# A decoder layer with routed experts: key product in half-precision triples, expert weights split in place, mix from one difference

## The chip, the cores and the metric

The kernel runs on one core of a Trainium2 chip. The metric is the device time of one execution in microseconds, the median of several runs. The engines named below are TensorE (matrix products, PE in the profile, its weight loads PEld), VectorE (DVE), ScalarE (ACT), GpSimd (POOL) and SyncE (SP), whose queue issues most transfers.

## The reference, cut to what matters

```python
x = x + attn(layernorm(x)); x = x + wkv_scan(w, u, layernorm(x), ctx); x = x + ffn(layernorm(x))   # x: 16 x 128 x 256
# attn (RWKV block, one step of wkv):
h = layer_norm(x) * g1 + b1; hh = h shifted by one token
k, v, r = [(h * m + hh * (1 - m)) @ W.T for m, W in ((tm_mk, Wk), (tm_mv, Wv), (tm_mr, Wr))]
x = x + sigmoid(r) * wkv(k, v) @ Wo.T
h = layer_norm(x) * g2 + b2; hh = h shifted by one token
kk = (h * cm_mk + hh * (1 - cm_mk)) @ Wkey.T                  # 256 -> 1024
x = x + sigmoid((h * cm_mr + hh * (1 - cm_mr)) @ Wcr.T) * (silu(kk) @ Wval.T)
# ffn: 2 shared experts on all 2048 tokens, 8 routed experts, the best 2 of 8 for each token
out = sum over the token's experts of weight * (silu(x @ wg.T) * (x @ wu.T)) @ wd.T  + the shared experts   # 256 -> 640 -> 256
```

## The kernel before

The 16 sequences are worked on two at a time, as eight items of 256 tokens. An item passes four stages whose steps carry their letter: `t_` (first half of the attention block: statistics, normalise, transpose on TensorE, mix, products k, v, r, the output product `t_o`, and `t_x1`), `c_` (second half: `c_turn`, mix, `c_kk(0..3)` for the key product, `c_cr`, `c_kv`), `d_` (the scan over time on VectorE, the transposes of its result y `d_yT`, the normalised `xf`, its high and low half-precision parts and the router's logits) and `e_` (the shared experts in five steps p: `e_g(p)`, `e_u(p)`, `e_down(p)`). `r_` steps rank the experts of a pair of items and scatter its rows into a table `rows` in DRAM, one region for each expert; the table is filled with zeros first (32 stores, `zero_rows`).

After the eight items come 39 blocks of up to 128 rows, each of one routed expert: `load_x` (a transposing load of rows), `gate_up`, SiLU and product, a split of h into high and low parts, a transposing transfer `turn_h` into `m_hT`, `down`, scaling (`take_y`), and a scatter-add into the output by GpSimd (`add_to_out`), each of which waits until the one before has landed. `down` of a block follows `gate_up` of the next but one. The first blocks are written out, the others are loops of six.

All expert products are done in half precision in triples: with x = xh + xl and w = wh + wl, the products xh wh, xl wh, xh wl are added up. The weights arrive as fp32 in 40 pieces of 128 x 960 (`load_raw`, four a expert, two buffers); ScalarE makes the high part (`p_hi`), VectorE the low part (`p_lo`). The shared experts' parts stay in `Ws`. The parts of routed experts go out to a DRAM tensor `pairs` (`store_pair`) and later come back into `W` (`load_weights`, `load_last_expert`), whose space is that of the stages' own buffers. The products of the t_ and c_ stages are in fp32, the key product among them.

The mix h * m + hh * (1 - m) is made by ScalarE and VectorE: for each of its five uses an item ScalarE reads the transposed, normalised values twice for each half of the channels (`parts`, lines 509 and 510), with gain and shift times m, and times 1 - m one token later; VectorE adds both (`mix`, line 760).

The order of every engine's steps in the eight items is written out by hand, step by step. `WARM` lists steps ahead of which TensorE does dummy products on `ones` while it waits; `BANK` gives the PSUM bank of each use.

## Time and profile before

| what | value |
|---|---|
| median of 3 runs | 644.56 us (643.38 to 644.92) |
| profiled execution | 645.49 us, its span 643.7 us |
| busy TensorE, VectorE, ScalarE, GpSimd | 590.7, 421.7, 378.8, 180.2 us |
| mean granted TensorE clock | 0.981 |
| DMA | 110.93 MB, of these 45.19 MB read from and 45.09 MB written to HBM |

The profile is of one execution. Matmuls are pipelined and their ends are modelled, so the time from one start to the next is the better measure of a run of them. An fp32 product appears as two records.

### The profile page before, as it was taken

The page shows a single profiled execution, that of the slowest core. Times are in us where ns is not written, and L with a number is a line of the kernel's source. Part 1 is how long each engine was busy: PE and PEld are TensorE (multiplying, and loading weights), DVE is VectorE, ACT ScalarE, POOL GpSimd, SP SyncE. Part 2 cuts the span into 40 slices and gives each one's busy share as a digit, 9 for nine tenths or more (in the row PEclk, how much of TensorE's full clock was granted, in tenths as well). Part 3 has the DMA queues.
Part 4 walks back from the last instruction along what each step waited for, and adds up shares of the span by engine and source line. Part 5 has one row for each costly group of instructions (what it writes and reads, how often), then busy time and mean ns, then how long its engine had stood idle before and what let it go on. Part 6 is the DMA issues. An engine that isn't in the chain of part 4 may idle for free. (4 is left out here: it accounts for less than half of the span.)

```text
span 643.7 us, 12939 instructions
## 1 busy us (share of the span) xinstructions
PE 590.7 (92%) x3909; PEld 457.2 (71%) x3910; DVE 421.7 (66%) x821; ACT 378.8 (59%) x646; POOL 180.2 (28%) x257
## 2 busy tenths in 40 slices
PE   6799889999999999999989887997999999999992
PEld 2477668888888888888978675854666665666661
DVE  3553697888889788878898797642545444545440
ACT  4796989978688877885984655321323333333320
POOL 3212343221633116310252012301232223322232
PEclk8999999999999999999999998998999999999996
DMA  6999622461254424384559969639877777777862
GB/s 216 400 413 391 262 80 63 132 178 37 85 156 156 152 83 146 132 299 148 188 197 308 347 221 310 216 83 169 121 121 118 111 120 113 119 119 119 121 104 38
DMA packets 126017, 110.93 MB, mean 172 GB/s; under 512 B 95504, under 2 KB 108688, under 8 KB 125584
## 3 DMA queue, kind: packets, MB, share of 16 engines
q1 hardware_dynamic: 118816, 100.85, 54.7%
q0 software_dynamic: 7152, 9.44, 9.0%
q8 instruction: 29, 0.48, 0.3%
q14 instruction: 20, 0.16, 0.1%
HBM read 45.19 MB, written 45.09 MB: 140 GB/s over the span
## 5 line engine op out<-in xcount | busy, mean ns | idle before, releaser
L1223 PE MATMUL psum<-xs,Ws 128*128 128x256 f16 x960 | 114.4, 275 | 8.6 <-DMA xs<-xrow 6.9
L1223 PEld LDWEIGHTS psum<-xs,Ws 128*128 128x128 f16 x960 | 94.4, 99 | 23.1 <-issue 4.8
L482 POOL DMA_INDIRECT out<-m_y,m_to x39 | 60.6, 1555 | 167.7 <-DMA out<-m_y,m_to 126.8
L1257 PE MATMUL psum<-W,m_x 128*128 x234 | 80.7, 345 | 7.8 <-issue 7.4
L1258 PE MATMUL psum<-W,m_x 128*128 x234 | 80.6, 345 | 0.0
L1259 PE MATMUL psum<-W,m_x 128*128 x234 | 80.4, 344 | 0.0
L1025 DVE TENSOR_TENSOR m_h<-m_sg,psum 128x512 f32<-128x512 f32 x39 | 26.8, 688 | 60.6 <-PE psum L1259 58.5
L1115 PE MATMUL psum<-c_mk_,aw_c 128*128 128x256 f32 x256 | 60.5, 382 | 1.6 <-DVE g_h L993 0.8
L671 ACT ACTIVATE m_sg<-psum 128x512 f32<-128x512 f32 x39 | 23.3, 597 | 62.6 <-PE psum L1259 62.6
L1257 PE MATMUL psum<-W,m_hT 128*128 x195 | 54.3, 279 | 5.9 <-DMA m_hT<-m_parts 5.9
L1122 PE MATMUL psum<-aw_c,c_st_ 128*128 128x256 f32 x256 | 58.0, 380 | 0.7 <-ACT c_st_ L581 0.7
L1249 PE MATMUL psum<-Ws,g_hi 128*128 128x256 f16 x320 | 55.5, 276 | 1.0 <-DVE g_lo L1001 1.0
L472 POOL DMA_INDIRECT rows<-xrow,r_ix x32 | 37.9, 1184 | 60.9 <-DVE xrow L955 40.7
L1259 PE MATMUL psum<-W,m_hT 128*128 x195 | 54.5, 279 | 0.0
L1258 PE MATMUL psum<-W,m_hT 128*128 x195 | 54.4, 279 | 0.0
L1115 PEld LDWEIGHTS psum<-c_mk_,aw_c 128*128 128x128 f32 x256 | 47.0, 190 | 8.9 <-issue 3.3
L1122 PEld LDWEIGHTS psum<-aw_c,c_st_ 128*128 128x128 f32 x256 | 47.5, 190 | 7.4 <-ACT c_st_ L581 1.4
L673 ACT ACTIVATE m_sg<-psum 128x128 f32<-128x128 f32 x39 | 10.8, 278 | 59.8 <-PE psum L1259 59.8
L1257 PEld LDWEIGHTS psum<-W,m_x 128*128 128x128 f16 x234 | 22.9, 98 | 30.4 <-issue 12.0
L1249 PE MATMUL psum<-Ws,g_lo 128*128 128x256 f16 x160 | 44.2, 276 | 0.0
L645 ACT ACTIVATE g_sg<-psum 128x512 f32<-128x512 f32 x40 | 24.0, 601 | 28.0 <-PE psum L1223 22.5
L1037 DVE TENSOR_SCALAR m_y<-psum,m_sum 128x256 f32<-128x256 f32 x39 | 18.9, 484 | 31.9 <-PE psum L1259 31.9
(215 smaller groups left out, 1233.8 us busy)
## 6 DMA issues: line engine op xcount, KB each, us to landing
raw<-expert_w SPq DMA_DIRECT2D x40, 480.0 KB, 4.2
rows<-zeros SPq DMA_DIRECT2D x32, 544.0 KB, 11.2
pairs<-pair SPq DMA_DIRECT2D x32, 480.0 KB, 4.8
W<-pairs SPq DMA_DIRECT2D x7, 1920.0 KB, 11.0
xin<-x SPq DMA_DIRECT2D x8, 256.0 KB, 3.4
xres<-x SPq DMA_DIRECT2D x8, 256.0 KB, 3.4
ctxin<-ctx SPq DMA_DIRECT2D x8, 256.0 KB, 3.2
out<-x SPq DMA_DIRECT2D x8, 256.0 KB, 3.2
```

Of the source, the lines that this page charges most:

```text
L472: g.indirect_dma_start(out=row_steps, out_offset=bass.IndirectOffsetOnAxis(ap=R["ix"][q % 2][:, j, m:m + 1], axis=0), in_=sent[:, m, j * E ...
L482: g.indirect_dma_start(out=out, out_offset=bass.IndirectOffsetOnAxis(ap=M["to"][at6][:], axis=0), in_=M["y"][at6 % 3][:], in_offset=None, ...
L645: act_fn(G["sg"][u % 2][:], ring[BANK[f"e_g{p}"][i]], ACT.Silu).then_inc(S["e_silu"], 1)
L671: act_fn(M["sg"][:, 0:512], pG[k], ACT.Silu).then_inc(S["b_silu"], 1)
L1025: v.tensor_tensor(M["h"][:, 0:512], M["sg"][:, 0:512], pU[k], ALU.mult).then_inc(S["b_h"], 1)
L1115: last = pe.matmul(ps[:, m * TOK:(m + 1) * TOK], w[:, c, o * P:(o + 1) * P], src[:, c, :], start=(c == 0), stop=(c == HC - 1))
L1122: last = pe.matmul(ps[:, n * H:(n + 1) * H], src[:, c, n * P:(n + 1) * P], w[:, c, :], start=(c == 0), stop=(c == inputs - 1))
L1223: last = pe.matmul(ps[:, m * TOK:(m + 1) * TOK], Ws[:, s, part, at:at + P], x_part[c], start=(c == 0 and part == 0 and x_part is high), st ...
L1249: last = pe.matmul(pE[:, n * H:(n + 1) * H], h[u % 2][:, a], Ws[:, s, part, at:at + H], start=(p == 0 and m == 0 and n == 0 and h is G["hi ...
L1257: pe.matmul(ps, x_of(0, c), w_of(0, c), start=(c == 0), stop=False)
L1258: pe.matmul(ps, x_of(0, c), w_of(1, c), start=False, stop=False)
L1259: last = pe.matmul(ps, x_of(1, c), w_of(0, c), start=False, stop=(c == inputs - 1))
```

## The change

- Key product: the key weights are loaded as fp32 into the buffer of the SiLU results and split into high and low parts where they were before; the mixed key input is split for each item (`c_khigh` on ScalarE, `c_klow` on VectorE), and each `c_kk` step does triples in half precision.
- Mix: ScalarE writes h once (`t_h`, `c_h`), VectorE takes the difference of neighbouring tokens (`t_d`, `c_d`) and forms each mix as difference times m plus the earlier token, one instruction for each half of the channels.
- Expert weights: the parts are written straight to their place in `Ws` or `W`; `pairs`, its stores and the loads from it are gone. Five routed experts are split among the items' steps, once the space in `W` is free. The twelve pieces of the last three experts are loaded into the space of `Ws` when the shared experts are done, and split one a block in blocks 0 to 11. TensorE waits ahead of `gate_up` for the pieces of the block's expert, a count worked out from the expert's number.
- Blocks: VectorE, ScalarE and SyncE write out 15 blocks instead of 9 or 3; TensorE has one loop instead of two.
- Layout and order: scan buffers move to the space of the staging buffers, all orders, `WARM` and `BANK` are new.

```diff
-WARM = dict(t_turn={0: 26, 1: 8, 3: 11}, t_k={0: 6, 1: 7}, t_v={3: 9}, t_o={0: 3, 1: 2}, e_g0={6: 14}, down={0: 8})
+WARM = dict(t_turn={0: 25, 1: 2, 3: 6}, t_k={0: 7}, t_o={0: 6}, c_turn={0: 8}, d_turn={0: 5}, d_yT={7: 6}, e_down1={6: 9}, e_u3={7: 6}, down={0: 6})
...
+            def load_raw(n):
+                if n < EARLY_PIECES:
+                    after(sp, S["p_lo"], n - 1)
+                    sp.dma_start(raw_of(n), expert_w[n]).then_inc(S["raw_in"][n % 2], 16)
+                else:
+                    sp.wait_ge(S["p_lo"], n - PIECES + 1)
+                    sp.wait_ge(S["e_down"], ITEMS * E_STEPS)
+                    sp.dma_start(raw_of(n), expert_w[n]).then_inc(S["late_in"][n % PIECES], 16)
...
+            load_x_item(0); load_consts(); load_ctx(0); load_raw(1); load_router(); load_raw(0); load_residual_x(0)
+            load_attention(0); load_attention(1); load_attention(2); zero_rows(7)(0); zero_rows(1)(0); zero_rows(0)(0)
+            zero_rows(3)(0); load_x_item(1); zero_rows(2)(0); load_raw(3); zero_rows(5)(0); zero_rows(4)(0); zero_rows(6)(0)
...
+            for n in range(EARLY_PIECES, EARLY_PIECES + PIECES):
+                load_raw(n)
+            for b in range(AT_START):
                 load_x(b + 2, (b + 2) % UNROLL)
-                load_last_expert(b)
                 turn_h(b, b % 2)
+                if EARLY_PIECES + PIECES + b < ALL_PIECES:
+                    load_raw(EARLY_PIECES + PIECES + b)
...
+            def turned_h(h, src, ln, ready):
                 for c in range(HC):
-                    act_fn(now[:, c, :]..., piece, ACT.Identity, bias=mixes[:, 2, m, c:c + 1], scale=mixes[:, 1, m, c:c + 1])
-                    last = act_fn(late[:, c, :, 1:T1], piece, ACT.Identity, bias=mixes[:, 4, m, c:c + 1], scale=mixes[:, 3, m, c:c + 1])
+                    last = act_fn(h[:, c, :, 1:T1], src[...], ACT.Identity, bias=V[ln + "_b"][c], scale=V[ln + "_g"][c])
...
-            def mix(now, late, ready):
-                v.tensor_tensor(now[...], now[...], late[:, :, :, 0:T]..., ALU.add).then_inc(ready, 1)
+            def step_of_h(d, h, ready):
+                v.tensor_tensor(d[:]..., h[:, :, :, 1:T1]..., h[:, :, :, 0:T]..., ALU.subtract).then_inc(ready, 1)
+            def mix(dst, d, h, share, ready):
+                for c in range(HC):
+                    last = v.scalar_tensor_tensor(dst[:, c, :]..., d[:, c], V[share][c], h[:, c, :, 0:T], ALU.mult, ALU.add)
+                last.then_inc(ready, 1)
...
+            for b in range(AT_START):
                 gate(b, b % 2)
                 row_ends_of(b, b % UNROLL, b // UNROLL)
                 if b >= 2:
                     take_y(b - 2, (b - 2) % UNROLL)
                 h_low(b, b % 2)
+                if EARLY_PIECES + b < ALL_PIECES:
+                    p_lo(EARLY_PIECES + b)
...
             def c_kk(j):
                 def step(i):
-                    pe.wait_ge(S["c_mixk"], i + 1)
-                    project(take_bank(f"c_kk{j}", i, "c_s", i * 4 + j + 1), Wkey, C["mixk"], S["c_kk"], (2 * j, 2 * j + 1))
+                    pe.wait_ge(S["c_klow"], i + 1)
+                    for m, o in enumerate((2 * j, 2 * j + 1)):
+                        for c in range(HC):
+                            for part, x_part in ((0, 0), (0, 1), (1, 0)):
+                                last = pe.matmul(ps[:, m * TOK:(m + 1) * TOK], Wkey[:, part, c, o * P:(o + 1) * P], C["kparts"][:, x_part, c], ...)
...
+            def gate_up(b, k, expert, entries=()):
+                e, w = expert
+                pe.wait_ge(S["p_lo"], e * PIECES + (E_S + 1) * PIECES)
...
-            e_g(4)(7); e_down(0)(7); e_u(3)(7); e_down(1)(7); e_u(4)(7); e_down(2)(7); e_down(3)(7); e_down(4)(7)
+            e_g(3)(6); e_g(4)(6); e_u(2)(6); e_u(3)(6); e_u(4)(6); d_yT(7); e_down(0)(6); e_down(1)(6); d_xfT(7)
+            e_down(2)(6); d_lg(7); e_down(3)(6); e_down(4)(6); e_g(0)(7); e_u(0)(7); r_prefix(3); e_u(1)(7); e_g(1)(7)
```

## Rows read from the trace of the kernel before

**Rows 1.** Busy time by stretch: us, then each engine, clock, DMA share, GB/s.
```profile
0.00:82.00 82.00, 68.50 (x297) 47.95 (x299) 41.76 (x97) 62.59 (x115) 24.75 (x67) 0.98 0.86 333
82.00:362.00 280.00, 274.72 (x1897) 239.87 (x1895) 237.46 (x407) 224.26 (x375) 83.24 (x139) 1.00 0.48 157
78.40:379.60 301.20, 290.14 (x2006) 250.54 (x2006) 254.68 (x427) 238.70 (x395) 86.06 (x143) 1.00 0.50 163
398.00:424.00 26.00, 24.44 (x194) 20.25 (x195) 16.27 (x36) 7.85 (x12) 8.73 (x8) 0.88 0.57 206
441.00:627.00 186.00, 179.17 (x1203) 117.48 (x1203) 91.23 (x219) 58.01 (x108) 55.97 (x36) 1.00 0.77 120
```

**Rows 2.** The chain that ended last: start, us, what.
```profile
391.02 7.24 DMA xs<-xrow
```

**Rows 3.** TensorE in order of time: start, us, instruction, idle before it.
```profile
81.75 0.65 PE L1109 MATMUL psum<-ident_sb,t_hnt 128*128 128x128 f32 x4
...
365.51 3.21 PE L1104 MATMUL psum<-r_ones 128*128 128x512 f16 x14
371.70 6.72 PE L1223 MATMUL psum<-xs,Ws 128*128 128x256 f16 x60 [2.98 <-DMA xs<-xrow]
379.61 0.65 PE L1182 MATMUL psum<-ident_sb,d_ndt 128*128 128x128 f32 x4 [1.19 <-DVE d_ndt L888]
...
423.68 0.39 PE L1257 MATMUL psum<-W,m_x 128*128 x1 [0.97 <-issue]
...
437.78 0.28 PE L1257 MATMUL psum<-W,m_hT 128*128 x1 [2.71 <-DMA m_hT<-m_parts]
```

**Rows 4.** GpSimd's scatter-adds in order of time: adds 1, 2 and 38.
```profile
448.80 1.59 POOL L482 DMA_INDIRECT out<-m_y,m_to  x1 [5.17 <-DVE m_y L1037]
455.70 1.55 POOL L482 DMA_INDIRECT out<-m_y,m_to  x1 [5.32 <-DMA out<-m_y,m_to]
...
636.08 1.55 POOL L482 DMA_INDIRECT out<-m_y,m_to  x1 [2.87 <-DMA out<-m_y,m_to]
```

**Rows 5.** TensorE in order of time, a run of each kind of product.
```profile
41.77 3.62 PE L1115 MATMUL psum<-c_mk_,aw_c 128*128 128x256 f32 x16
45.22 1.89 PE L1122 MATMUL psum<-aw_c,c_mr_ 128*128 128x256 f32 x8
...
320.21 1.47 PE L1223 MATMUL psum<-xs,Ws 128*128 128x256 f16 x12
321.52 1.89 PE L1115 MATMUL psum<-c_mk_,aw_c 128*128 128x256 f32 x8
```

**Rows 6.** Groups of instructions: shapes, count, busy us, mean ns, idle before.
```profile
L770 DVE TENSOR_TENSOR pair<-raw,pair 128x960 f16<-128x960 f32 x32 | 36.7, 1148 | 2.1 <-ACT pair L664 2.0
L1001 DVE TENSOR_TENSOR g_lo<-g_h,g_hi 128x512 f16<-128x512 f32 x40 | 27.3, 684 | 8.6 <-ACT g_hi L653 8.6
L859 DVE TENSOR_TENSOR d_ext<-d_ext,ctxin 128x1024 f32<-128x1024 f32 x8 | 9.7, 1216 | 6.0 <-issue 3.3 <-ACT d_ext L606 2.7
L509 ACT ACTIVATE t_mk_<-psum,mixes 128x256 f32<-128x256 f32 x16 | 9.0, 565 | 9.0 <-PE psum L1109 9.0
L851 DVE SCALAR_TENSOR_TENSOR d_dlt<-d_ot,vec,d_kTt 128x256 f32<-128x256 f32 x16 | 7.7, 480 | 0.0
L760 DVE TENSOR_TENSOR t_mk_<-t_mk_,t_latek 128x512 f32<-128x512 f32 x8 | 5.5, 681 | 18.6 <-ACT t_latek L510 18.5
```

**Rows 7.** Transfers by kind: count, KB each, median us from issue to landing.
```profile
pairs<-pair SPq DMA_DIRECT2D x32, 480.0 KB, 4.8
W<-pairs SPq DMA_DIRECT2D x7, 1920.0 KB, 11.0
xs<-xrow SPq DMA_TRANSPOSE x16, 3.1
```

**Rows 8.** SyncE's queue in order of time: the load of block 0.
```profile
415.22 1.25 SPq L317 DMA_TRANSPOSE m_x<-rows  x1
```

**Rows 9.** All transfers of the scatter-adds, from issue to landing.
```profile
DMA to landing us min/median/max: 3.6/4.3/6.0
```

More of the change, by code:

```diff
@@ L102, in build @@
         padded = [P, HC, NS, T1]
+        padded_off = [P, HC, NS, T]
         seqs = [P, SEQS, T]
@@ L530, in t_hn, with t_h @@
                 last.then_inc(S["t_hn"], 1)
-            def t_parts(n):
-                def step(i):
-                    act.wait_ge(S["t_turned"], i + 1)
-                    if i == 0:
-                        act.wait_ge(S["mixes"], 9)
-                    after(act, S["t_" + n], i)
+            def t_h(i):
+                act.wait_ge(S["t_turned"], i + 1)
+                for n in "kvr":
                     after(act, S["t_mix" + n], i)
-                    parts(F["mix" + n], F["late" + n], pF, "tm_m" + n, S["t_parts_" + n])
-                return step
+                turned_h(F["h"], pF, "ln1", S["t_h"])
             def t_q(i):
@@ L757, in stats, with p_lo @@
                 last.then_inc(s_mv, 1)
-            def mix(now, late, ready):
-                v.tensor_tensor(now[:].rearrange("p c (n t) -> p (c n) t", n=NS), now[:].rearrange("p c (n t) -> p (c n) t", n=NS),
-                                late[:, :, :, 0:T].rearrange("p c n t -> p (c n) t"), ALU.add).then_inc(ready, 1)
-            def p_lo(j):
-                def step(p):
-                    dve.wait_ge(S["p_hi"][j], p + 1)
-                    if p < E_S:
-                        high, low = [Ws[:, p, part, j * SPLIT:(j + 1) * SPLIT] for part in range(2)]
-                    else:
-                        high, low = pair[j % 2][:, 0, :], pair[j % 2][:, 1, :]
-                    v.tensor_tensor(low, raw[j % 2][:], high, ALU.subtract).then_inc(S["p_lo"][j], 1)
-                return step
+            def step_of_h(d, h, ready):
+                v.tensor_tensor(d[:].rearrange("p c n t -> p (c n) t"), h[:, :, :, 1:T1].rearrange("p c n t -> p (c n) t"),
+                                h[:, :, :, 0:T].rearrange("p c n t -> p (c n) t"), ALU.subtract).then_inc(ready, 1)
+            def mix(dst, d, h, share, ready):
+                for c in range(HC):
+                    last = v.scalar_tensor_tensor(dst[:, c, :].rearrange("p (n t) -> p n t", n=NS), d[:, c], V[share][c], h[:, c, :, 0:T], ALU.mult, ALU.add)
+                last.then_inc(ready, 1)
+            def p_lo(n):
+                dve.wait_ge(S["p_hi"], n + 1)
+                v.tensor_tensor(split_of(n, 1), raw_of(n), split_of(n, 0), ALU.subtract).then_inc(S["p_lo"], 1)
             def t_stats(i):
@@ L1075, in _ @@
+            e_h(3)(7); e_lo(2)(7); e_h(4)(7); e_lo(3)(7); e_lo(4)(7); e_base(7)
+            for b in range(AT_START):
                 gate(b, b % 2)
```

490 lines of the change are left out of this document (241 added, 249 removed).

## The prediction, made before the changed kernel was run

> **What bounds the kernel now.** I read the stretches first, then TensorE's order of time, then the chain that ended last, then the queue of the scatter-adds. From the third item's end to the last item of the front part TensorE is the bound: busy 274.72 of 280 us, VectorE 237.46 and ScalarE 224.26 [rows 1]. Before that the start is a chain of hand-overs: TensorE busy 68.50 of 82 us, clock-keeping products included, ScalarE 62.59. After it comes the last item's chain: the transposes of y (`d_yT(7)`) start at 379.61, the transposed row `xs` comes 18.7 us later, and the first expert block starts at 423.68 [rows 2, 3]. In the block part TensorE is busy 179.17 us for some 37 blocks, 4.8 each [rows 1], and the 39 scatter-adds on GpSimd's queue, each waiting for the one before, come every 5.06 us ((636.08 - 448.80) / 37) and end last [rows 4]. I name the points S (fourth `t_turn`, 81.75), Y (379.61) and G (423.68) [rows 3].
>
> **Key product.** A `c_kk` step is four fp32 products. Sixteen records take 45.22 - 41.77 = 3.45 us, so eight (one step) take 1.73. In half precision it is 12 products, and 12 of that shape take 321.52 - 320.21 = 1.31 us [rows 5]. The saving is 0.42 us a step, 13.4 us for 32 steps.
>
> **VectorE.** The mix becomes one difference and two `scalar_tensor_tensor` of 256 elements in place of an addition of 512. Five mixes an item cost 0.681 each now; two halves would cost 2 x 0.480, the price of the `scalar_tensor_tensor` of that size in `d_dl` [rows 6]: +0.279 x 40 = 11.2 us. Sixteen differences at 0.681 are 10.9, eight low parts of the key input at 0.684 are 5.5, the low parts of the key weights 2 x 1.216 = 2.4. Twelve of the forty weight pieces leave for the block part: -12 x 1.148 = -13.8. The small constants of the mixes, which go too, are left out. Sum: +16.2 us on VectorE ahead of the blocks.
>
> The row shows the price of splitting: half the elements still take 0.480 of 0.681 us [rows 6]. The Trainium skill, "VectorE: DVE Perf Modes", section "The TRN2 errata", says that each instruction with operands in SBUF pays a fixed extra, and advises tiles of 512 or more; that speaks against this part, and the trace agrees. By its fp32 formula, (256 + 151) / 0.96 = 424 ns, the 80 halves would be an estimated 33.9 us, where the row gives 38.4, and the sum 11.7 us.
>
> **ScalarE.** 160 activations of the mixes at about 0.565 us [rows 6] become 32 (-72 us), 12 pieces leave (12 us, priced like VectorE's), the high parts add some 7. It falls well below the others, so I cost it at nothing; what covers it is TensorE's own work in the middle. Without that cover the gain would be larger, never a loss.
>
> **Start, to S.** TensorE's order holds eight `c_kk` steps before S now and four afterwards, all else equal in number: 8 x 1.73 - 4 x 1.31 = 8.6 us less. SP's queue is moved as well: x of item 0 goes first, but two weight pieces, the context and the residual now go ahead of the attention weights, about 1 MB more, 3 us at the 333 GB/s of this stretch [rows 1]; and x of item 1 goes behind four stores of zeros. I cost both at nothing: statistics, normalising, transposes and the mix cover the first, item 0's whole chain the second. Without the cover the 3 us count. I take -8.6. Bounds: nothing (VectorE gets about 10 of its 16 us here and could pace it) and, as part of TensorE's idle time (82 - 68.50 = 13.5) may go too, 5 below that.
>
> **Middle, S to Y.** The order now puts five more shared-expert steps ahead of Y (+5 x 1.31 = 6.6), and its 28 `c_kk` at 1.31 replace 24 at 1.73 (-4.8): +1.7 us of TensorE work. Against it stands idle time: 301.2 - 290.14 = 11.1 us, and 3.2 us of clock-keeping products, most of it in the last 15 us before Y [rows 1, 3]. I take 5 of these 14.3 us as filled: -3.3. The check is VectorE: 254.68 us busy between 78.4 and 379.6; its order between the same steps gains 27 x 0.279 + 11 x 0.681 + 7 x 0.684 + 0.7 - 12 x 1.148 = 6.7, so 261.4 of about 297 us, 88% for 84.6% now. That is why not all 14 us are taken. Bounds: -12.6 (all filled) and +6.7 (VectorE keeps its 46.5 us of waits).
>
> **End, Y to G, 44.1 us.** `xs` took 7.24 us where the median is 3.1 [rows 2, 7]; it ran beside loads and stores of split weights. Of those the change takes away 32 stores of 480 KB, seven loads of 1920 and three of 640. So -4. The last routing product now stands behind two steps of the last item (2.6 us); the scatter of rows behind it, eight transfers on GpSimd's queue, lets the first block's rows be loaded at 415.22 [rows 8], landing some 4 us ahead of G, and loses most of this margin: +0.5. The 15 steps of the last item stay. Sum -3.5; bounds -7 (the granted clock of 0.88 after the gap comes back too [rows 1]) and +2 (routing is late).
>
> **First blocks.** The first `down` waits 2.71 us for `m_hT` at 437.78 [rows 3]. Loads of the last expert stood between the blocks in SP's queue; now four raw pieces go ahead of the loop, and further ones wait in SP's queue for `p_lo` of the block, with the next `load_x` and `turn_h` queued behind. I take -2.5; bounds -4 and +2.
>
> **Late pieces.** Eight loads of 480 KB and twelve pairs of split instructions fall into the first twelve blocks. A block has VectorE 91.23 and ScalarE 58.01 of 186 us over all [rows 1], so 1.15 us more on VectorE lies beside TensorE's 4.8. On the scatter chain an add lands in 4.3 us at the median and 6.0 at most [rows 9]: between nothing and 8 x 1.7 = 14 us. I take +2: a piece moves in 1.4 us at 333 GB/s [rows 1], and only part of that meets an add; but what is late here stays late, as adds every 5.06 us are no faster than the blocks. The new wait on TensorE, with its register arithmetic, comes ahead of each `gate_up`. I cost it at nothing: the 37 blocks there, each entered through two waits already, leave TensorE idle for 186 - 179.17 = 6.8 us in all [rows 1], 0.18 each. If it doubled that, it would be 7 us, part of them under the adds.
>
> **Sum.** -8.6 - 3.3 - 3.5 - 2.5 + 2 = -15.9 us. The profiled execution took 645.49 (span 643.7), the median is 644.56, 0.9 less. 645.5 - 15.9 = 629.6 on its scale, 629 against the median.
>
> **Rivals.**
> 1. VectorE becomes the bound and paces the front part. For it: 16 us more work, already 85% busy, serial chains. Against: ScalarE, which ends some of its waits, is freed. Place: from the start to Y. Price: about 10 us up to S and 6.7 to Y instead of -11.9, so 645.5 + 16.7 - 4 = 658. It decides where VectorE's idle time between the same steps stays at its 46 us or grows; the forecast needs 36 (297 - 261).
> 2. Late pieces slow the scatter chain, 14 us instead of 2: 641. For it: the chain ends last and has almost no slack to TensorE. Against: y has three buffers, and only eight loads fall there. The Trainium skill, "DMA: Bandwidth & Descriptors", section "Issuing engines are not separate DMA queues", says that transfers from all queues share the same 16 engines and interleave, which would make this happen; that the longest add here took 6.0 us for a median of 4.3 [rows 9] agrees, without showing that it is the cause.
> 3. The start gains nothing, as it is bound by the hand-overs: 629 + 8.6 = 638.
> 4. The triples are no cheaper than fp32, so the change does not do what it says: 629 + 13.4 = 643. Against: 109 ns a product (1.31 / 12) in [rows 5].
>
> **How the numbers follow.** Forecast 0.55 (its own range 617 to 636), rival 1 0.16, rival 2 0.12, rival 3 0.13, rival 4 0.04. Within 0.3% (642.6 to 646.5, about what a measurement of this kernel can tell) lie half of rival 4 and some of rivals 1 and 2: 0.08; slower 0.16; faster 0.76. The low end takes all fills: -8.6 - 5 - 12.6 - 7 - 4 = -37, 608, of which I leave out the last 3: 611. The high end reaches through rivals 2 to 4, 645 (the doubled entry of the blocks lies inside), and leaves out rival 1.
>
> **What would show it.** `c_kk` at 109 ns a product; the fourth `t_turn` near 73; VectorE near 88% between there and Y; Y near 368; `xs` of the last item within 4 us of its issue; G near 408; adds every 5 us. Wrong it would be if TensorE shows many waits on VectorE in the middle, or if the adds spread to 6 us.

## The result: 641.5 us, 0.55% faster

The changed kernel took 641.47 us at the median of 14 runs (639.0 to 646.38), the kernel before 644.67 beside it: a ratio of 0.9945, interval 0.9923 to 0.9967. The forecast had the direction and a range that held the time, but of the 15.9 us it promised 3.5 came. The profiled execution took 641.84 us, span 640.0. Its points are S 77.02, Y 376.57 and G 418.18.

The profile after, in the four stretches between these points (us, then each engine's busy time with its instructions: TensorE, its weight loads, VectorE, ScalarE, GpSimd; granted clock, DMA share, GB/s); the last two lines are parts of the second stretch:
```profile
0.00:77.02 77.02, 59.22 (x275) 42.07 (x277) 49.12 (x106) 44.61 (x73) 19.76 (x69) 0.93 0.90 355
77.02:376.57 299.55, 291.80 (x2182) 253.65 (x2182) 260.32 (x454) 201.89 (x307) 87.47 (x137) 0.98 0.21 65
376.57:418.18 41.61, 34.93 (x279) 26.64 (x280) 30.75 (x71) 15.97 (x24) 12.14 (x13) 0.96 0.28 81
418.18:640.00 221.82, 196.80 (x1293) 127.32 (x1293) 110.30 (x246) 73.46 (x129) 61.54 (x39) 0.97 0.79 131
...
77.00:90.00 13.00, 12.65 (x71) 10.02 (x72) 10.84 (x18) 8.89 (x14) 8.44 (x10) 0.75 0.35 116
105.00:120.00 15.00, 14.82 (x80) 12.63 (x81) 11.02 (x25) 12.65 (x20) 6.05 (x11) 0.81 0.15 44
```
The kernel before, cut at the same points:
```profile
0.00:81.75 81.75, 68.26 (x295) 47.70 (x296) 41.51 (x97) 62.34 (x115) 24.50 (x67) 0.98 0.86 333
81.75:379.61 297.86, 287.58 (x1995) 249.55 (x1996) 251.37 (x420) 235.36 (x388) 83.49 (x139) 1.00 0.51 164
379.61:423.68 44.07, 38.39 (x324) 32.39 (x325) 31.28 (x72) 18.31 (x29) 11.55 (x13) 0.92 0.73 222
423.68:643.70 220.02, 196.49 (x1295) 127.53 (x1295) 97.59 (x234) 62.83 (x117) 60.63 (x39) 0.97 0.73 115
```
Stretch by stretch the span changed by -4.73, +1.69, -2.46 and +1.80 us, together -3.7. Forecast were -8.6, -3.3, -3.5 and -0.5. Only the third stretch is near. The granted clock, 1.00 in the middle before, is 0.98, and in two pieces of it 0.75 and 0.81. These are single profiles: in the five kernels whose steps up to Y are those of the change (the change itself, e3, e6, e9 and e10 below), S came at 75.6 to 78.5 us and the second stretch took 298.4 to 299.6, so a point can move by some 1.5 us without an edit.

TensorE after, in order of time (start, us, instruction, idle before it), to be read beside [rows 3]:
```profile
77.02 1.12 PE L1112 MATMUL psum<-ident_sb,t_hnt 128*128 128x128 f32 x4 [3.75 <-ACT t_hnt L507]
...
78.47 7.79 PE L1166 MATMUL psum<-c_kparts,aw_c 128*128 128x256 f16 x48 [0.33 <-DVE c_kparts L821]
...
123.11 4.10 PE L1166 MATMUL psum<-c_kparts,aw_c 128*128 128x256 f16 x36 [0.69 <-DVE t_at L770]
...
376.57 0.65 PE L1198 MATMUL psum<-ident_sb,d_ndt 128*128 128x128 f32 x4 [1.02 <-DVE d_ndt L887]
...
418.18 0.39 PE L1276 MATMUL psum<-W,m_x 128*128 x1 [1.08 <-issue]
...
427.64 0.39 PE L1276 MATMUL psum<-W,m_x 128*128 x1 [2.80 <-issue]
```
The fourth `t_turn` waited 3.75 us for ScalarE's `t_hnt`. The `c_kk` products behind it took 7.79 / 48 = 162 ns each, where the later ones took 4.10 / 36 = 114. The wait for `m_hT` in the first block is gone; the third block now waits 2.80 us instead.

Back along the first of these waits. SyncE's queue (start, us, instruction), then the landing of x of the fourth item (median us from issue to landing), then VectorE (the statistics of the third and of the fourth item) and ScalarE:
```profile
44.73 10.38 SPq L316 DMA_DIRECT2D rows<-zeros  x8
55.15 1.73 SPq L272 DMA_DIRECT2D xin<-x  x1
...
xin<-x SPq DMA_DIRECT2D x1, 256.0 KB, 14.8
...
44.75 0.75 DVE L728 BATCH_NORM_STATS2 t_st<-xin 128x6 f32<-128x256 f32 x2 [1.82 <-DMA xin<-x]
...
70.00 0.75 DVE L728 BATCH_NORM_STATS2 t_st<-xin 128x6 f32<-128x256 f32 x2
...
72.21 1.88 ACT L653 ACTIVATE Ws<-raw 128x960 f16<-128x960 f32 x2
74.94 1.08 ACT L494 ACTIVATE t_xnt<-xin,t_rr 128x256 f32<-128x256 f32 x2
76.06 0.91 ACT L507 ACTIVATE t_hnt<-t_xnt,t_rr 128x256 f32<-128x256 f32 x2
```
SyncE needed 10.38 us to issue eight stores of zeros, x behind them was issued at 55.15 and landed at 69.95, and the statistics of that item began at 70.00. VectorE was busy until then, so x of the fourth item came just as VectorE was free for it; one item earlier VectorE had stood idle for x, 1.82 us. Then ScalarE split two weight pieces first. S is the end of this chain, not of TensorE's work.

The block part: SyncE's queue at the third block's rows, the landing of the first four late pieces, GpSimd's first and fifth add, and the landing of all 39:
```profile
418.32 1.81 SPq L289 DMA_DIRECT2D Ws<-expert_w  x4
422.39 1.21 SPq L302 DMA_TRANSPOSE m_x<-rows  x1
...
Ws<-expert_w SPq DMA_DIRECT2D x4, 480.0 KB, 5.9
...
436.38 2.48 POOL L463 DMA_INDIRECT out<-m_y,m_to  x1 [29.25 <-DVE m_y L1036]
...
462.07 1.55 POOL L463 DMA_INDIRECT out<-m_y,m_to  x1 [3.23 <-DVE m_to L1015]
...
DMA to landing us min/median/max: 3.7/4.1/6.6
```
The same adds before, first and fifth:
```profile
442.01 1.61 POOL L482 DMA_INDIRECT out<-m_y,m_to  x1 [32.68 <-DVE m_y L1037]
...
465.57 1.55 POOL L482 DMA_INDIRECT out<-m_y,m_to  x1 [3.52 <-DMA out<-m_y,m_to]
```
The first four steps between adds are 6.42 us ((462.07 - 436.38) / 4) for 5.89 before, and the longest landing is 6.6 for 6.0 [rows 9]. The add that was 5.6 us ahead at the first is 3.5 ahead at the fifth.

### The profile page after: what moved, and what is told of

It reads as the page before. It is cut to its first block, busy times and chain, and to the rows that moved or that the text cites. A ratio compares the mean times of both kernels' runs of the same rounds, so it can differ in the third digit from the quotient of the medians.

```text
span 640.0 us, 13042 instructions
## 1 busy us (share of the span) xinstructions
PE 582.7 (91%) x4029; PEld 449.7 (70%) x4030; DVE 450.5 (70%) x875; ACT 335.9 (52%) x532; POOL 180.9 (28%) x257
## 4 chain that ended last, share of the span: by engine, by line
PE 29%; DMA 11%; DVE 8%; issue 6%; ACT 2%; POOL 1%; SPq 0%; POOLq 0%; DVEq 0%; ACTq 0%
DMA out<-m_y,m_to 9%; PE psum L1276 7%; PE psum L1278 7%; PE psum L1277 7%; PE psum L1125 3%; PE psum L1268 2%; PE psum L1238 2%; PE psum L1166 2%; DMA raw<-expert_w 1%; DVE d_ndt L883 1%; DMA m_x<-rows 1%; DVE W L746 1%; DVE g_lo L1000 1%; DVE g_h L992 1%; ACT W L653 1%
## 5 line engine op out<-in xcount | busy, mean ns | idle before, releaser
L1238 PEld LDWEIGHTS psum<-xs,Ws 128*128 128x128 f16 x960 | 93.9, 98 | 15.6 <-DVE g_h L992 0.9
L453 POOL DMA_INDIRECT rows<-xrow,r_ix x32 | 35.9, 1122 | 75.4 <-DVE xrow L954 43.3
L1166 PE MATMUL psum<-c_kparts,aw_c 128*128 128x256 f16 x384 | 45.9, 281 | 1.0 <-DVE t_at L770 0.7
L1166 PEld LDWEIGHTS psum<-c_kparts,aw_c 128*128 128x128 f16 x384 | 38.3, 101 | 8.1 <-DVE t_at L770 1.0
```

Source lines behind the costliest of these rows:

```text
L453: g.indirect_dma_start(out=row_steps, out_offset=bass.IndirectOffsetOnAxis(ap=R["ix"][q % 2][:, j, m:m + 1], axis=0), in_=sent[:, m, j * E ...
L1166: last = pe.matmul(ps[:, m * TOK:(m + 1) * TOK], Wkey[:, part, c, o * P:(o + 1) * P], C["kparts"][:, x_part, c], start=(c == 0 and part == ...
L1238: last = pe.matmul(ps[:, m * TOK:(m + 1) * TOK], Ws[:, s, part, at:at + P], x_part[c], start=(c == 0 and part == 0 and x_part is high), st ...
```

## The experiments

All are edits of the changed kernel unless said otherwise. Ratios are to the kernel before, run on the same chip. Single executions of one kernel differ by up to some 8 us here (639.0 to 646.4 in the change), so verdicts are taken from ratios; stretches are read from one profile each. The y of a block is its scaling (`take_y`), which its add waits for.

**e1_clock.** More clock-keeping products, for the middle's half clock.
```diff
-WARM = dict(t_turn={0: 25, 1: 2, 3: 6}, t_o={0: 6}, c_turn={0: 8}, d_turn={0: 5}, d_yT={7: 6}, ...
+WARM = dict(t_turn={0: 42, 1: 8, 3: 22}, t_o={0: 9}, c_turn={0: 12}, d_turn={0: 12, 1: 5}, d_lg={0: 6}, d_yT={7: 9}, ...
```


> The changed kernel with more clock-keeping products ahead of six waits of TensorE (t_turn of items 0, 1 and 3, d_turn of items 0 and 1, d_lg of item 0, and a few in the last item); nothing else. In the changed kernel the granted clock fell to 0.5 in 11.73 to 18.55, 66.34 to 69.75, 76.58 to 83.41 and 103.89 to 110.71 us, each time behind waits, and c_kk of item 1 took 7.79 us for 48 products. Theory, the clock is what the middle lost: 48 products in 5.3 us, the stretch from the fourth t_turn to the transposes of y of the last item shrinks from 299.6 to 294 to 296 us, the time is 634 to 638 us. Rival, VectorE's longer chain paces the middle: the clock is held, TensorE only waits more, the stretch stays at 298 to 300 and the time at 640 to 642.

Ratio 0.9948 (0.992 to 0.9976), as without the edit. Its middle:
```profile
77.77:374.65 296.88, 289.57 (x2196) 251.06 (x2196) 260.46 (x454) 201.78 (x307) 87.69 (x137) 1.00 0.21 66
...
L1107 PE MATMUL psum<-r_ones 128*128 128x512 f16 x20 | 4.8, 379 | 0.0
```
The stretch is 2.67 us shorter, at clock 1.00. The blocks of this profile then took 226.1 us from G to the end, where they had taken 221.8. The clock cost the stretch time; its gain did not reach the end.

**e2_start.** ScalarE's order, and VectorE's to match: x of item 0 ahead of the first weight piece, two later pieces behind item 3; in SP's queue pieces 7 and 8 behind x of item 4.
```diff
-p_hi(0); t_xn(0); p_hi(1); t_hn(0); t_h(0); key_high(); ...
+t_xn(0); t_hn(0); t_h(0); p_hi(0); p_hi(1); key_high(); ...
```


> The changed kernel with two places of the start's order mended: item 0 is normalised and transposed ahead of the first two weight pieces on ScalarE and VectorE, and item 3 is normalised ahead of the pieces 5 and 6 (x of item 4 then goes ahead of piece 7 in SP's queue). Theory, weight pieces in front of the normalising on ScalarE cost the start its gain: the first t_turn at 9 to 10 us instead of 13.72, t_k of item 0 at 14.5 to 15.5 instead of 17.61 (the attention weights then end its wait), the fourth t_turn at 73 to 74.5 instead of 77.02, the time 637 to 639. Rival, the start is paced by VectorE's sum of work or by the loads beside it: the first t_turn is earlier, but the fourth stays at 76 to 77 and the time at 640.5 to 642.

0.9974 (0.9948 to 1.0). The first `t_turn` came at 9.4 for 13.7, but S at 76.25, no earlier than in kernels without the edit: TensorE now waited for the attention weights instead.
```profile
13.46 3.06 PE L1107 MATMUL psum<-r_ones 128*128 128x512 f16 x7 [3.47 <-DMA aw_t<-attn_w]
```

**e3_late.** Late pieces two blocks later: none loaded ahead of the loop.
```diff
-            for n in range(EARLY_PIECES, EARLY_PIECES + PIECES):
-                load_raw(n)
...
-                if EARLY_PIECES + b < ALL_PIECES:
-                    p_hi(EARLY_PIECES + b)
+                if 0 <= b - 2 < ALL_PIECES - EARLY_PIECES:
+                    p_hi(EARLY_PIECES + b - 2)
```


> The changed kernel with the twelve late pieces split two blocks later, and their first four loads one a block behind the block's own loads instead of ahead of the first block's. Theory, those four loads of 480 KB held up the rows of block 2 (5.06 us from issue to landing) and with them the third gate_up (2.80 us of wait, then 3.4 us at the half clock): from the first gate_up to the first y 14 to 15 us instead of 16.9, from there to the end no longer than before, the time 638.5 to 640. Rival, a load of rows meets a late piece wherever it is put: the wait moves to a later block, 641 to 642.

0.994 (0.9904 to 0.9976). From G to the first block's y it took 12.74 us for 16.90, but to the 37th block's y 202.5 for 202.8: the delay moved to later blocks, where TensorE waited 1.48 us for a block's rows at 429.64.

**e4_fp32.** Key product back in four fp32 products; its splits left out.
```diff
-            act.wait_ge(S["key_low"], HC)
...
-            ... t_d(0); t_mix("k")(0); t_mix("v")(0); t_mix("r")(0); key_low()
+            ... t_d(0); t_mix("k")(0); t_mix("v")(0); t_mix("r")(0)
```


> The changed kernel with the key product in fp32 again (key weights loaded in place, no high and low parts of key weights and key input); its order and all else stay as changed. Theory, TensorE bounds the front part from the second item on, and the triples give 0.42 us a step: 32 steps cost 13.4 us more, of which 28 lie behind the fourth t_turn or just ahead of it and the rest in the start; the time is 650 to 655. Rival, VectorE paces the front part (it is relieved of some 8 us here): 638 to 643.

1.0111 (1.0069 to 1.0153); S to Y 307.0 for 299.55. By the ratios the triples, their splits paid, save 1.0111 - 0.9945 = 0.0166, some 10.7 us (give or take 3). Rival 4 is out.

**e5_loads.** SP's loads of the start in another order, together with e2's orders: the attention weights ahead of context, residual and router, x of item 1 ahead of the zeros (its statistics earlier on VectorE too).
```diff
-load_x_item(0); load_consts(); load_ctx(0); load_raw(1); load_router(); load_raw(0); load_residual_x(0)
-load_attention(0); load_attention(1); ...
+load_x_item(0); load_consts(); load_attention(0); load_raw(0); load_raw(1); load_attention(1); load_x_item(1)
+load_residual_x(0); load_attention(2); ...
```


> The second experiment's kernel (normalising ahead of the weight pieces) with the start's loads in another order: the attention weights ahead of context, residual and router, x of item 1 ahead of the stores of zeros, and its statistics ahead of item 0's recurrence on VectorE. In the second experiment t_k of item 0 waited 3.47 us for the attention weights and the second t_turn 3.40 us behind x of item 1, which landed at 25 us. Theory, the order of the loads is what the start lost next: t_k of item 0 at 12.5 to 14 us (16.4), the second t_turn at 26 to 28 (30.8), the fourth at 70 to 73 (76.25), the time 636 to 639. Rival, item 0's chain over three engines and VectorE's sum of work pace the start: what is gained ahead is lost by the fourth t_turn, which stays at 75 to 76.5, the time 641 to 644.

0.9981 (0.995 to 1.0012). The first `t_k` came at 13.5 for 17.6, S at 75.45. That is four us earlier at the first item and not two at the fourth.

**e6_noload.** The twelve late loads left out; the splits stay.
```diff
-                    sp.wait_ge(S["p_lo"], n - PIECES + 1)
-                    sp.wait_ge(S["e_down"], ITEMS * E_STEPS)
-                    sp.dma_start(raw_of(n), expert_w[n]).then_inc(S["late_in"][n % PIECES], 16)
```


> The changed kernel without the twelve loads of the late pieces: ScalarE and VectorE split what lies in their place, so that the weights of the last three routed experts are not the reference's; the splits and their order stay. Theory, the loads are what costs the block part: the rows of block 2 land 3 us after their issue and the third gate_up doesn't wait (2.80 us), the first four scatter-adds come every 5.0 to 5.5 us instead of 6.4, from the first gate_up to the 37th y 198 to 200 us instead of 202.8, the time 637.5 to 639.5. Rival, the split instructions on ScalarE and VectorE or the new wait of TensorE cost it: 202 to 203 us, the time 641 to 642.

0.9856 (0.9813 to 0.9899): 0.0089 under the change, some 5.7 us (give or take 3), for the loads alone. Its first and fifth adds, and the landing of all 39:
```profile
433.77 2.48 POOL L459 DMA_INDIRECT out<-m_y,m_to  x1 [25.06 <-DVE m_y L1032]
...
457.29 1.55 POOL L459 DMA_INDIRECT out<-m_y,m_to  x1 [3.74 <-DMA out<-m_y,m_to]
...
DMA to landing us min/median/max: 3.7/4.2/5.8
```
Adds every 5.88 us, as before the change. From G to the 37th y 199.4 us for 202.8, and to the end 218.6 for 221.8.

**e7_onemix.** Each mix as one instruction of 512 in place of two of 256, with one scalar for both halves.
```diff
-                for c in range(HC):
-                    last = v.scalar_tensor_tensor(dst[:, c, :]..., d[:, c], V[share][c], h[:, c, :, 0:T], ...)
-                last.then_inc(ready, 1)
+                v.scalar_tensor_tensor(dst[:]..., d[:]..., V[share][0], h[:, :, :, 0:T]..., ...).then_inc(ready, 1)
```


> The changed kernel with each mix as one scalar_tensor_tensor of 512 elements in place of two of 256: the second half of the channels is mixed with the first half's shares, so the result is not the reference's. It takes 40 x 0.28 = 11 us off VectorE, 27 x 0.28 = 7.5 us of it between the fourth t_turn and the transposes of y. Theory, VectorE (87 per cent busy there) does not pace the middle: the stretch of 299.6 us shrinks by less than 2 us, the time is 639 to 641. Rival, VectorE paces it: the stretch is 292 to 294 us, the start 1 to 3 us shorter, the time 632 to 635.

0.9946 (0.992 to 0.9972), S 76.3, S to Y 300.6. Less work on VectorE changed nothing: rival 1 is out.

**e8_all.** e1's products (fewer at the first and the fourth `t_turn`), e3 and e5 together.
```diff
-WARM = dict(t_turn={0: 25, 1: 2, 3: 6}, ...
+WARM = dict(t_turn={0: 26, 1: 8, 3: 14}, ...
...
-                    p_hi(EARLY_PIECES + b)
+                    p_hi(EARLY_PIECES + b - 2)
```


> The start's new orders of instructions and loads (as in e2 and e5), the clock-keeping products (as in e1, fewer ahead of the first t_turn and the fourth) and the late pieces two blocks later (as in e3), all together. Theory, start and clock add up: the fourth t_turn at 69 to 72 us, 295 to 297 us from there to the transposes of y, the block part 222 to 224 us, the time 632 to 636. Rival, what comes earlier is lost again by waits of other engines and by the scatter-adds: 639 to 642.

1.0026 (0.9992 to 1.006), a miss: no gain, and some 5 us slower than the change. S came at 77.96, Y at 379.82. Whatever costs the time, these three edits together don't take it away.

**e9_nosplit.** Late loads left out, and their splits taken from the blocks to the last item; no new wait on TensorE.
```diff
-                if EARLY_PIECES + b < ALL_PIECES:
-                    p_hi(EARLY_PIECES + b)
...
-                pe.wait_ge(S["p_lo"], e * PIECES + (E_S + 1) * PIECES)
+                pe.wait_ge(S["p_lo"], ALL_PIECES)
```


> The changed kernel with nothing of the late pieces left in the block part: no late loads, the twelve pairs of split instructions ahead of the first block (from stale data, so the last three experts' weights are not the reference's), and TensorE's wait ahead of each gate_up on a constant in place of a register's value. The time before the first block grows by what the twelve pairs cost there; the stretch of interest is from the first gate_up to the end, 218.6 us in the sixth experiment (no loads) and 221.8 in the changed kernel. Theory, the loads are all of the block part's cost: 217.5 to 219.5 us, waits of TensorE put down to issue 9 to 10 us as in the sixth experiment. Rival, the splits and the register wait cost too: 214 to 216.5 us, those waits back at 7 to 8 us, the step from one block to the next at the turns of the loop 6.0 to 6.2 us in place of 6.5.

1.0104 (1.0077 to 1.0131), as the splits now stood ahead of G (Y to G 52.3 us for 41.6). In the blocks: 200.4 us from G to the 37th y, with the splits inside (e6) 199.4. But the first y came late here, 15.5 us behind G for 12.7, behind a wait of 5.67 us ahead of G; from the first y to the 37th it was 184.9 for 186.6. So splits and register wait cost at most some 1.7 us there.

**e10_twowaits.** The new wait on TensorE a second time.
```diff
                 pe.wait_ge(S["p_lo"], e * PIECES + (E_S + 1) * PIECES)
+                pe.wait_ge(S["p_lo"], e * PIECES + (E_S + 1) * PIECES)
```


> The changed kernel with TensorE's new wait on a register's value, ahead of each gate_up, issued twice (the register arithmetic twice too). Theory, the wait lies behind the products still running and costs nothing: the time stays at 640.5 to 642.5 us, the step from block to block at 4.88. Rival, it costs some 0.1 us a block and more at the turns of the loop: 3 to 6 us more, 644 to 648.

0.9964 (0.9934 to 0.9994), not told apart from 0.9945. Costing the wait at nothing holds within this noise, some 2 us.

**e11_clock_noload.** e1 and e6 together.
```diff
+WARM = dict(t_turn={0: 42, 1: 8, 3: 22}, t_o={0: 9}, c_turn={0: 12}, ...
...
-                    sp.dma_start(raw_of(n), expert_w[n]).then_inc(S["late_in"][n % PIECES], 16)
```


> The first and the sixth experiment together: clock-keeping products ahead of six waits, and no loads of late pieces (the last three experts' weights are not the reference's). In the first, TensorE reached the 37th y 3.2 us earlier than in the changed kernel, but the scatter-adds, one behind the other at 5.26 us between the fifth and the 21st, ended 2.5 us later. Theory, a scatter chain held up by the late loads swallowed what the clock gave: without the loads it shows, 634 to 636 us against 637.7 in the sixth. Rival, the clock gives nothing that lasts to the end: 637 to 639.

0.986 (0.9831 to 0.9889), the same as e6: with the loads away the added products still gave nothing to the time.

**e12_pieces.** Four weight pieces behind item 3's `t_h` on ScalarE and behind its first mixes on VectorE, and pieces 6 to 8 behind x of item 4 in SP's queue.
```diff
-t_xn(2); t_hn(2); t_h(2); c_hn(1); p_hi(4); ... d_exp1(0); p_hi(5); p_hi(6); d_exp2(0); t_xn(3); t_hn(3)
+t_xn(2); t_hn(2); t_h(2); c_hn(1); ... d_exp1(0); d_exp2(0); t_xn(3); t_hn(3)
+... t_h(3); p_hi(4); p_hi(5); ... p_hi(6); p_hi(7); ...
```


> The changed kernel with the split of weight pieces 4 to 7 behind the fourth t_turn on ScalarE and VectorE (their loads as soon as that allows, x of item 4 ahead of them). This takes 4.0 us off ScalarE, 4.6 us off VectorE and 3.08 us of ScalarE's wait for a load out of the stretch from the third t_turn to the fourth (24.6 us). Theory, the start is a chain of hand-overs that stand behind other work in the queues of ScalarE and VectorE: the fourth t_turn at 72.5 to 75 us instead of 77.0, and most of this is left at the transposes of y; 638 to 640. Rival, the work put off is paid for behind the fourth t_turn, where item 3 waits for it: the fourth t_turn earlier, the transposes of y at 376 to 377 all the same, 641 to 643.

0.9917 (0.9884 to 0.9951); S 76.77. The pieces were not what item 3 waited for. What it waited for showed in VectorE's row:
```profile
69.86 0.75 DVE L728 BATCH_NORM_STATS2 t_st<-xin 128x6 f32<-128x256 f32 x2 [0.35 <-DMA xin<-x]
```
VectorE was idle for only 0.35 us ahead of the statistics (2.71 one item earlier), but what ended the wait was x, 14.3 us after its issue. That pointed to the zeros ahead of it.

**e13_zeros.** Only SP's order is another: stores of zeros moved behind x of items 1 to 4, and with them pieces 7 and 8 behind x of item 4.
```diff
-load_attention(2); zero_rows(7)(0); ... zero_rows(3)(0); load_x_item(1); zero_rows(2)(0); ...
-... zero_rows(6)(3); load_x_item(3); ...
+load_attention(2); load_x_item(1); zero_rows(7)(0); ... load_x_item(2); load_residual_x(1)
+load_raw(4); zero_rows(2)(0); ... zero_rows(3)(1); load_x_item(3); ...
```


> The changed kernel with SP's queue alone in another order: x of items 1 to 4 ahead of stores of zeros that stood in front of them (12 of the 32 stores are issued before x of item 3 instead of all 32; 16 come behind the fourth t_turn), pieces 2 and 3 together, piece 7 behind x of item 4. In the changed kernel x of items 1, 2 and 3 took 12.6, 15.0 and 14.8 us to land, the last at 69.95 us, and the statistics of item 3 began at 70.00. Theory, the stores of zeros in front of x set the fourth t_turn: x lands within 3 to 8 us, the third t_turn at 49 to 51 us instead of 52.4, the fourth at 73 to 75.5 instead of 77.0 (the rest needs VectorE's and ScalarE's order changed too), the time 637.5 to 640. Rival, the loads only look late, as VectorE and ScalarE have other work in front: the third t_turn at 52 to 53, the fourth at 76 to 77.5, the time 641 to 642.

0.9893 (0.986 to 0.9926). S came near the 73 us of the forecast, below all five kernels with the change's start (75.6 to 78.5), and x of the fourth item landed 3.5 us after its issue:
```profile
73.77 0.66 PE L1113 MATMUL psum<-ident_sb,t_hnt 128*128 128x128 f32 x4 [3.99 <-ACT t_hnt L508]
...
xin<-x SPq DMA_DIRECT2D x1, 256.0 KB, 3.5
```
Most of the gain was there an item earlier: the third `t_turn` came at 49.78 for 52.39.

**e14_zstart.** e13 with e5's orders, and the statistics of item 3 earlier on VectorE.
```diff
-... t_g(2); d_o(0); d_dl(0); c_mix("k")(1); t_stats(3)
+... t_g(2); t_stats(3); d_o(0); d_dl(0); c_mix("k")(1)
```


> The order of stores of the experiment before, with the attention weights ahead of the weight pieces, the normalising of items 0 and 3 ahead of weight pieces on ScalarE and VectorE, and the statistics of items 1 and 3 earlier on VectorE (as far as x has landed). Theory, with x no longer late the earlier edits of the start take effect: the second t_turn at 26 to 27.5 us, the third at 47 to 50, the fourth at 69 to 73 instead of 77.0, the transposes of y of the last item at 369 to 373 instead of 376.6, the time 633 to 637.5. Rival, item 0 to 2's chain over three engines holds the fourth t_turn at 75 to 77 all the same, or the stretch behind it grows by as much: 640 to 643.

0.9881 (0.9836 to 0.9926); S 71.78, two us below e13, but the fifth `t_turn` at 104.9, where e13 had 104.0. Where the two us went, on ScalarE and then TensorE:
```profile
79.18 1.00 ACT L655 ACTIVATE Ws<-raw 128x960 f16<-128x960 f32 x1 [3.26 <-DMA raw<-expert_w]
...
82.15 2.74 PE L1168 MATMUL psum<-c_kparts,aw_c 128*128 128x256 f16 x12 [4.00 <-ACT c_st_ L567]
```
The splitting of a piece, `p_hi(7)`, waits for its load, and `c_st_` stands behind it on ScalarE. The wait comes with the new order of loads, in which piece 7 goes behind x of item 4 (1.56 us in e13 already); in the change ScalarE reached the piece without idling:
```profile
81.38 0.99 ACT L653 ACTIVATE Ws<-raw 128x960 f16<-128x960 f32 x1
```

**e15_zclock.** e14 with some of e1's products.
```diff
-WARM = dict(t_turn={0: 25, 1: 2, 3: 6}, ... e_down1={6: 9}, e_u3={7: 6}, ...
+WARM = dict(t_turn={0: 26, 1: 8, 3: 8, 4: 4}, ... e_down1={6: 15}, e_u3={7: 15}, ...
```


> The experiment before with clock-keeping products ahead of the waits of d_lg of item 0, d_turn of item 1 and t_turn of item 4, two more ahead of the fourth t_turn, and more in the last item. Theory, start and clock add up: the fourth t_turn at 69 to 73 us, 295 to 297.5 us from there to the transposes of y, the time 631 to 635. Rival, what the clock gives is taken by waits on other engines: within 1.5 us of the experiment before.

0.9987 (0.9962 to 1.0012), a miss, some 7 us above e14 on the same chip. Y to G rose to 43.9 us, and the adds from the 5th to the 21st came every 5.31 us, so that the blocks took 226.7 from G to the end. Why is open.

**e16_piece7.** e14 with that piece behind item 1's `c_silu` steps, which make `c_st_`, on ScalarE.
```diff
-p_hi(5); p_hi(6); c_hn(2); t_h(3); p_hi(7); c_silu(0)(1); ...
+p_hi(5); p_hi(6); c_hn(2); t_h(3); c_silu(0)(1); ... t_tanh(3); p_hi(7); ...
```


> The fourteenth experiment's kernel with weight piece 7 split later, behind the recurrence's functions of item 3 on ScalarE and behind d_y of item 0 on VectorE. There its high part waited 3.26 us for its load, ahead of the silus of item 1, and c_kk waited 4.00 us behind them; the fourth t_turn had gained 5.2 us on the changed kernel and the fifth only 1.2 (104.9). Theory, this wait is where the start's gain went: c_kk of item 1 without that wait, the fifth t_turn at 100.5 to 102.5, the transposes of y at 370.5 to 373, the time 633.5 to 637. Rival, TensorE's idle time ahead of the fifth t_turn is set by the chain through x of item 0 and its router: the fifth t_turn stays at 104 to 105, the time at 637 to 640.

0.9871 (0.9832 to 0.9909), by the ratio not told apart from e14. In the profile the fifth `t_turn` came 4.2 us earlier than there, and Y 3.9:
```profile
100.66 0.96 PE L1114 MATMUL psum<-ident_sb,t_hnt 128*128 128x128 f32 x4 [0.17 <-ACT t_hnt L509]
...
370.73 0.66 PE L1200 MATMUL psum<-ident_sb,d_ndt 128*128 128x128 f32 x4 [1.02 <-DVE d_ndt L889]
```

**e17_piece7_clock.** e16 with twelve products more, at item 3, item 1's `d_turn` and item 0's routing.
```diff
-WARM = dict(t_turn={0: 25, 1: 2, 3: 6}, ... d_turn={0: 5}, ...
+WARM = dict(t_turn={0: 25, 1: 2, 3: 8}, ... d_turn={0: 5, 1: 4}, d_lg={0: 6}, ...
```


> The same with twelve clock-keeping products more, at three places of the start alone (d_lg of item 0, d_turn of item 1, fourth t_turn), none more in the last item. Theory, the half clock behind the fifth t_turn goes: from it to the transposes of y 268 to 269 us in place of 270, the time 1 to 2 us below the run beside it. Rival, the clock gives nothing that lasts to the end: within 1 us of it or slower.

636.23 us, 0.9851 (0.9826 to 0.9877): the fastest version that computes everything, ahead of both kernels, its interval wholly under that of the change (0.9923 to 0.9967). Against e16 no difference is shown.

**e18_sum.** e17 without the late loads, to see whether the missed terms add up.
```diff
-                    sp.dma_start(raw_of(n), expert_w[n]).then_inc(S["late_in"][n % PIECES], 16)
```


> The seventeenth experiment's kernel without the twelve loads of the late pieces, as in the sixth (the last three experts' weights are not the reference's). Theory, the start's queue, the clock and the late loads are the three terms that the prediction missed, and they add: the loads are worth 3 to 6 us here too, the time 630 to 633, near the 629 forecast; from the first gate_up to the 37th y 198.5 to 200 us instead of 204.1. Rival, with the start mended the blocks are held by the scatter-adds whatever the loads do: 634.5 to 637.

630.59 us, 0.9777 (0.9739 to 0.9815). Its four stretches:
```profile
0.00:71.80 71.80, 58.68 (x278) 40.97 (x279) 46.37 (x104) 42.82 (x71) 20.44 (x70) 0.95 0.67 250
71.80:368.29 296.49, 290.22 (x2193) 251.66 (x2193) 262.43 (x456) 203.48 (x309) 84.41 (x135) 0.99 0.30 98
368.29:409.81 41.52, 34.93 (x280) 26.63 (x280) 30.78 (x71) 15.96 (x24) 12.15 (x13) 0.96 0.27 82
409.81:628.60 218.79, 194.89 (x1293) 126.75 (x1293) 110.10 (x246) 73.34 (x129) 63.00 (x39) 0.98 0.68 106
```
S 71.8, Y 368.3 and G 409.8 stand near where the forecast put them (near 73, 368 and 408). That is in part luck, as e18 also has orders of instructions and loads which the forecast did not count on. What held the change back is what these edits took away: the place of x in the queue, with the orders of the start (in e16 4.1 us at S, 5.4 at the fifth `t_turn` and 5.8 at Y), and the late loads (5 by the ratios). The two nearly add: e17 is 0.0094 under the change, e6 0.0089, e18 0.0168.

## Why the prediction was right in direction and wrong in size

**Key product: right.** The group of all its products is busy 45.9 us for 60.5 us of 256 fp32 products before, and 43.7 in e1, with the clock held:
```profile
L1166 PE MATMUL psum<-c_kparts,aw_c 128*128 128x256 f16 x384 | 45.9, 281 | 1.0 <-DVE t_at L770 0.7 <-DVE c_kparts L821 0.3
```
That is 14.6 us less for the 13.4 forecast; by e4's ratio 10.7 of them reach the time. (Products overlap, 45.9 / 384 = 120 ns each, so the 281 ns of one in this row, from its own start to its end, is no price of a step.)

**VectorE: right.** The halves cost 482 ns for the 480 forecast. VectorE is busy 260.32 of 299.55 us between S and Y, 87% for 88% forecast, and e7 shows that it paces nothing.
```profile
L741 DVE SCALAR_TENSOR_TENSOR c_mr_<-c_dt,vec,c_ht 128x256 f32<-128x256 f32 x12 | 5.3, 482 | 0.2
```

**ScalarE: missed as an engine in order.** By its sum it was rightly costed at nothing, but its order was not looked at: `p_hi(0)` held the first item's normalising back behind a load for 5.83 us. Taking that away gave nothing at S while x came late (e2), and with the orders of e5 some 2 us once it did not (73.77 in e13, 71.8 to 72.9 in e14 to e18).
```profile
9.99 1.00 ACT L653 ACTIVATE Ws<-raw 128x960 f16<-128x960 f32 x1 [5.83 <-DMA raw<-expert_w]
```

**Start, -8.6: wrong, -4.7.** The step that failed is "I cost both at nothing ... item 0's whole chain the second". TensorE's work fell as summed: without clock-keeping products, 17.4 us of them before and 16.9 after, from 50.9 to 42.3.
```profile
L1107 PE MATMUL psum<-r_ones 128*128 128x512 f16 x59 | 16.9, 439 | 3.5 <-POOL ident_sb L373 2.0 <-DVE x L787 1.6
```
But with some 31 us idle or clock-keeping ahead of S in the kernel before, that sum did not set S. I followed x of item 1 behind four stores and stopped; x of items 2 and 3 went behind 16 and 32 of them (10 and 21 before). The fourth x landed 14.8 us after its issue (7.3 before, 3.5 in e13), VectorE stood idle 1.82 us for the third, and with SP's order alone changed S was 73.8. The Trainium skill, "DMA: Bandwidth & Descriptors", section "Queues, rings and completion order", tells of a ring for each queue on each DMA engine; x standing behind the stores of its own queue agrees, and e13's 3.5 us beside 14.8 is the number. The 3 us for 1 MB ahead of the attention weights were indeed covered: with e2's earlier x the wait for them showed (3.47), and with e5's order it went, each without a gain at S.

**Middle, -3.3: wrong, +1.7.** Idle time and clock-keeping together fell from 15.6 us (297.86 - 287.58 + 5.3; the forecast's 14.3 left out the nine products ahead of `t_v`) to 9.25 (299.55 - 291.80 + 1.5), 6.3 for the 5 forecast. The step that failed is "+1.7 us of TensorE work": the work rose by 8.0, from 282.3 to 290.3. With the clock held in e1 it was 289.57 - 4.8 = 284.8, +2.5. The missing term is the clock: the same products took 5.5 us longer than in e1, since in pieces of the stretch the granted clock was at the lower of its two levels, 1.2 GHz, behind waits that fewer clock-keeping products (6 in this stretch for 23) no longer filled.
```profile
L1107 PE MATMUL psum<-r_ones 128*128 128x512 f16 x6 | 1.5, 379 | 0.0
```
Of the 5.5, e1 gave 2.7 back in the stretch; 3.3 went into its own products, less 0.4 of idle time that they filled. The Trainium skill, "TensorE: Matmul & The Clock Gate", section "HAM oscillation", says that waits between groups of products let the clock fall, so that the next group starts slow; the trace agrees, 162 ns a product behind the wait of 3.75 us and 114 later. That the clock cost the time anything was not shown: e1, e11 and e17 held it better and were not measurably faster than the same kernels without, and e15 was slower.

**End, -3.5: right, -2.5.** `xs` took 2.5 us from issue to landing for the 7.24 of [rows 2], within the 4 forecast.
```profile
xs<-xrow SPq DMA_TRANSPOSE x2, 2.5
```

**First blocks, -2.5: wrong, about nothing.** The 2.71 us went, and 2.80 came back at the third block, whose rows were loaded behind and beside four late pieces (issued 422.39, landed by my reading at 427.45). G to the first y was 16.90 us for 17.04; without the loads it was 12.74 (e6). The two profiles from G to the first y, the change and e6:
```profile
418.18:435.08 16.90, 14.10 (x76) 7.95 (x77) 7.58 (x16) 7.40 (x12) 0.00 (x0) 0.90 0.98 245
419.74:432.48 12.74, 12.42 (x76) 7.51 (x77) 7.41 (x17) 7.02 (x12) 0.00 (x0) 1.00 0.36 72
```
The same 76 products take 1.7 us more in the change, at a granted clock of 0.90 for 1.00, and idle time is 2.5 us more; the DMA share is 0.98 for 0.36.

**Late pieces, +2: a price of that kind, at another place.** The loads cost 5.7 us by e6 (0.9945 to 0.9856), 5.7 by e11 beside e1, and 4.8 by e18 beside e17, each give or take 3; in the profiles G to the end is 3.2 us shorter in e6 and 4.2 in e18. The step that failed is "what is late here stays late". The adds did fall behind, as forecast: their longest landing was 6.6 us with the loads and 5.8 without, the first four steps 6.42 and 5.88, and the fifth add stood 4.7 us behind its y for 2.8 in e6. But at the 21st add it was 1.4 in both, and from the first y to the end the blocks took 204.9 us with the loads and 205.8 without. In these profiles the loads are paid ahead of the first y (4.2 us against e6, 4.0 in e17 against e18), through the rows queued behind them and the lower clock, and not on the scatter chain. That the blocks from the first y on took 1.9 us more than before (203.0), near the +2, is luck, as they take as long without the loads. The splits cost at most some 1.7 us and the new wait nothing measurable (e9, e10). The Trainium skill, "DMA: Bandwidth & Descriptors", section "Issuing engines are not separate DMA queues", says that transfers issued by different engines run on the same 16 DMA engines and interleave; the longest landing of GpSimd's adds, 6.6 us beside SyncE's loads and 5.8 without, agrees.

**What stays open.** In the profiles of e1, e12 and e15 the blocks took 226 us (221.8 in the change), though nothing of theirs was edited. Adds came every 5.26 to 5.31 us from the 5th to the 21st, and each block's y stood 6 to 9 us ahead of its add from the 15th to the end; in the other kernels this lag was 1.3 to 2.6 us at the 21st. Why was not settled. The three profiles are of executions slower than their kernels' medians (644.3 for 643.1, 645.1 for 640.9, 647.6 for 645.1), so it may belong to the execution and not to the edit. Where the lag stays, a gain ahead of the blocks does not reach the end.

The rivals: 1 and 4 out (e7, e4); 3, a start that gains nothing, half true, as it gained half for a reason in the queue; of 2 the late adds are there, but its 14 us are not, and what the loads cost was paid ahead of the first y.

## What to carry to other kernels

Where a third of a stretch is idle or clock-keeping, a cheaper product is no gain of that stretch until the chain that ends it has been followed: each load by its place in the queue that issues it, each instruction by what stands ahead of it on its engine, for every item and not the first alone. A load moved into the background still has a price where a small load that an engine waits for is queued behind it: the late loads of 480 KB cost this kernel about 5 us by the ratios, and in the profiles nearly all of it stood at the rows of the third block.

## What was not expected of the hardware

- Eight stores of zeros held SyncE for 10.38 us at their issue, and a load of 256 KB behind such stores took 14.8 us to land, and 3.5 in e13, where fewer of them stood ahead.
- More clock-keeping products were no cure: with the clock at 1.00 through the whole middle (e1) the time was the same, and in e15 it was 7 us longer than in e14.
- Four loads in the queue ahead of one block's rows cost 4.2 us up to the first y, though TensorE waited only 2.80 us for these rows: the products behind the wait ran at the lower clock.
